# A two-layer graph network: a shorter last block, earlier columns, and another order of two turns between the layers

**Trace summary.** How to read it: one execution, slowest core, us unless ns; L and a number is a source line. 1 busy time by engine, 2 the same in 40 slices (tenths; PEclk the granted TensorE clock), 3 DMA queues, 4 the chain that set the end, 5 groups by cost and what they waited for, 6 DMA issues and landing times.

```text
span 3677.4 us, 100342 instructions
## 1 busy us (share of the span) xinstructions
PE 2745.1 (75%) x14906; PEld 2113.2 (57%) x14907; DVE 2018.9 (55%) x17557; ACT 2059.9 (56%) x15342; POOL 2746.0 (75%) x2976
## 2 busy tenths in 40 slices
PE   6776666666666666666678888888788878878786
PEld 4444444444444444444467777776677767767675
DVE  3145555554555554555446666666666666666564
ACT  3145555555555555555456666666666666666663
POOL 7777777777777777777577777777777777777776
PEclk9889999898999999998758767868777877787777
DMA  5222222222222222222232222222222222222221
GB/s 130 54 54 54 55 55 54 55 56 55 55 54 55 56 54 55 54 55 55 68 94 55 52 52 52 56 53 52 52 56 52 52 55 53 53 52 56 51 57 43
DMA packets 191267, 209.23 MB, mean 57 GB/s; under 512 B 82188, under 2 KB 145060, under 8 KB 191212
## 3 DMA queue, kind: packets, MB, share of 16 engines
q0 software_dynamic: 91520, 140.76, 18.3%
q1 hardware_dynamic: 99692, 67.85, 6.6%
HBM read 198.67 MB, written 9.60 MB: 57 GB/s over the span
## 4 chain that ended last, share of the span: by engine, by line
POOL 57%; issue 23%; PE 8%; DVE 5%; ACT 2%; DVEq 2%; DMA 1%; SPq 1%; POOLq 1%; ACTq 1%
POOL g L707 56%; DVE xgT L479 3%; PE bank L860 2%; PE bank L847 2%; PE bank L836 1%; ACT xgT L479 1%; DVEq L475 1%; PE bank L810 1%; DMA g<-in_x_dram,idx 1%; DVE g L1468 1%; PE bank L802 1%; ACTq L475 0%; PE bank L893 0%; SPq L430 0%; PE bank L894 0%
## 5 line engine op out<-in xcount | busy, mean ns | idle before, releaser
L707 POOL DMA_INDIRECT g<-in_x_dram,idx x1436 | 1356.8, 945 | 438.7 <-issue 436.2
L707 POOL DMA_INDIRECT g<-x_rows,idx x1424 | 1344.2, 944 | 437.0 <-issue 421.7
L479 DVE COPY xgT<-spare 96x4 uint8 x15072 | 1197.6, 196 | 834.7 <-issue 833.0
L479 ACT COPY xgT<-spare 96x4 uint8 x13840 | 1384.9, 189 | 401.1 <-issue 392.3
L847 PE MATMUL bank<-V_s,hT 97*128 97x96 f32 x3136 | 556.9, 348 | 313.0 <-DVE g L1468 307.1
L860 PE MATMUL bank<-onehot,g 128*96 128x80 f32 (+1 forms) x6272 | 768.9, 291 | 4.8 <-DVE aggA L1447 4.8
L860 PEld LDWEIGHTS bank<-onehot,g 128*96 128x96 f32 x6272 | 749.0, 207 | 5.9 <-issue 5.6
L847 PEld LDWEIGHTS bank<-V_s,hT 97*128 97x128 f32 x3136 | 519.9, 256 | 369.5 <-DVE g L1468 231.1
L810 PE MATMUL bank<-g,ident 128*128 128x384 f32 (+1 forms) x784 | 374.0, 562 | 358.2 <-DMA g<-in_x_dram,idx 354.4
L1132 ACT ACTIVATE g<-bank 128x384 f32<-128x384 f32 x392 | 190.4, 486 | 613.0 <-PE bank L810 607.5
L1203 ACT ACTIVATE hT<-bank,cols 96x512 f32<-96x512 f32 x392 | 259.2, 680 | 375.3 <-PE bank L836 356.6
(11 more groups left out here) (115 smaller groups left out, 1372.8 us busy)
## 6 DMA issues: line engine op xcount, KB each, us to landing
gx<-in_x_dram SPq DMA_DIRECT2D x3344, 0.4 KB
gx<-x_rows SPq DMA_DIRECT2D x3072, 0.4 KB
ea<-in_edge_attr_dram SPq DMA_DIRECT2D x196, 128.0 KB
g<-in_x_dram,idx POOLq DMA_INDIRECT x1436
g<-x_rows,idx POOLq DMA_INDIRECT x1424
ea<-in_edge_attr_dram SPq DMA_DIRECT2D x196, 68.0 KB
shared<-in_x_dram SPq DMA_DIRECT2D x25, 187.5 KB
shared<-in_x_dram SPq DMA_DIRECT2D x12, 384.0 KB, 4.0
```

What stands on the lines that cost most here:

```text
L479: last = self.copy(xgT_bytes[:, to:to + 4], xT_bytes[:, ds(col, 4)])
L707: nc.gpsimd.indirect_dma_start(out=g[:, u, j * D:(j + 1) * D], out_offset=None, in_=table[:, :], in_offset=bass.IndirectOffsetOnAxis(ap=id ...
```

**Starting point.**

| what | value |
|---|---|
| time, median of 3 runs | 3679.57 us (3679.22 to 3681.03) |
| profiled execution: its own time / span of its trace | 3679.29 us / 3677.4 us |
| GpSimd busy | 2746.0 us (75%) |
| TensorE busy | 2745.1 us (75%) |
| ScalarE busy / VectorE busy | 2059.9 us (56%) / 2018.9 us (55%) |
| gathers (L707) in the first / second layer | 1,436 / 1,424 |
| granted TensorE clock, mean | 0.831 of full speed |

**Reference program.**

```python
def layer0(x, src, dst, edge_attr, We, be, W1, b1, W2, b2, gamma, beta):
    msg = relu(x[src] + edge_attr @ We + be)
    h = x + segment_sum(msg, dst, num_segments=x.shape[0])
    h = relu(h @ W1 + b1) @ W2 + b2
    h = (h - mean(h, axis=0)) * rsqrt(var(h, axis=0) + 1e-5) * gamma + beta
    return relu(h)

def layer1(x, src, dst, edge_attr, W1, b1, W2, b2, Ws, bs, Wn, bn):
    w = relu(edge_attr @ W1.T + b1) @ W2.T + b2
    agg = segment_sum(w * x[src], dst, num_segments=x.shape[0])
    return relu(x @ Ws.T + bs + agg @ Wn.T + bn)

x = layernorm(x + layer0(x, src, dst, edge_attr_32, ...))
x = layernorm(x + layer1(x, src, dst, edge_attr_17, ...))
```

**Change tried.**

- The last block of each layer keeps four tiles: its lower four are not gathered, not waited for and not summed, and its edge attributes are loaded as four tiles. A mask covers what is not used.
- In the first layer the rounds with columns begin with round 3 in place of round 5; to have `xT` complete by then, three groups of x are turned for each early block in place of two.
- In the second layer 16 columns of the third tile go from VectorE to ScalarE.
- Between the layers TensorE turns chunk c back before it turns the result of chunk c-4.

```diff
-    COL_FROM = (5, 1)
+    COL_FROM = (3, 1)
...
-                  2: ((0, 88, 20), (0, 108, 20)), 3: ((2, 0, 16), (2, 16, 16))}
-    ACT_SECOND = {0: ((1, 64, 20), (2, 112, 16)), 1: ((1, 84, 24), (1, 108, 20)),
-                  2: ((2, 32, 20), (2, 52, 20)), 3: ((2, 72, 20), (2, 92, 20))}
+                  2: ((0, 88, 20), (0, 108, 20)), 3: ((2, 0, 16),)}
+    ACT_SECOND = {0: ((1, 64, 20), (2, 108, 20)), 1: ((1, 84, 24), (1, 108, 20)),
+                  2: ((2, 16, 24), (2, 40, 20)), 3: ((2, 60, 24), (2, 84, 24))}
...
+    XT_STEP = 3
...
-                        if layer == 0 and isinstance(t, int) and XT_SLOTS <= t * RING + u - 1 < XT_LOADS:
-                            load_x(t * RING + u - 1)
+                        if layer == 0 and isinstance(t, int) and XT_SLOTS <= t * RING + u < XT_LOADS:
+                            load_x(t * RING + u)
...
+            def gather(layer, table):
+                with pool.Fori(0, COL_FROM[layer]) as t:
                     for u in range(RING):
...
+                        gather_block(layer, table, t, u, 0, TILES)
+                with pool.Fori(COL_FROM[layer], ROUNDS - 1) as t:
+                    for u in range(RING):
+                        gather_block(layer, table, t, u, 0, TILES - (u in SHORT))
+                for u in range(RING):
+                    gather_block(layer, table, ROUNDS - 1, u, HALF * (u == RING - 1), TILES - (u in SHORT))
...
                 def window(of):
-                    for j in range(TILES):
+                    low = HALF if isinstance(b, int) and b == BLOCKS - 1 else 0
+                    for j in range(low, TILES):
...
                         if isinstance(t, int):
-                            for n in range(2 * (t * RING + u), min(2 * (t * RING + u + 1), XT_GROUPS)):
+                            for n in range(XT_STEP * (t * RING + u), min(XT_STEP * (t * RING + u + 1), XT_GROUPS)):
                                 turn_x(n)
...
             def turn_back(c, u):
 
                 v = u % 2
-                if lag(c, RING):
-                    turn_x1(c - RING, u)
                 pe.wait_ge(z_ready, c + 1)
                 chunk_reuse(pe, y_ready, c)
                 for k in range(KN):
                     last = nc.tensor.transpose(ps_row[v][0:PN, k * D:(k + 1) * D], by_node(z[:, v, :])[:, k, :],
                                                ident[0:D, 0:D])
                 last.then_inc(row_made, 1)
+                if lag(c, RING):
+                    turn_x1(c - RING, u)
```

More of the change, by code:

```diff
@@ L70, in gnn_two_layers_kernel @@
     META = 12
-    SHARED = (BLOCKS * BLOCK - E) // TILES
+    LAST = BLOCK // 2
+    SHARED = ((BLOCKS - 1) * BLOCK + LAST - E) // HALF
+    assert SHARED * HALF == (BLOCKS - 1) * BLOCK + LAST - E and 0 <= SHARED <= P
     ROW_U = RING // 2
@@ L89, in gnn_two_layers_kernel @@
     DVE_SECOND = {0: ((0, 0, 24), (0, 24, 20)), 1: ((0, 44, 24), (0, 68, 20)),
-                  2: ((0, 88, 20), (0, 108, 20)), 3: ((2, 0, 16), (2, 16, 16))}
-    ACT_SECOND = {0: ((1, 64, 20), (2, 112, 16)), 1: ((1, 84, 24), (1, 108, 20)),
-                  2: ((2, 32, 20), (2, 52, 20)), 3: ((2, 72, 20), (2, 92, 20))}
+                  2: ((0, 88, 20), (0, 108, 20)), 3: ((2, 0, 16),)}
+    ACT_SECOND = {0: ((1, 64, 20), (2, 108, 20)), 1: ((1, 84, 24), (1, 108, 20)),
+                  2: ((2, 16, 24), (2, 40, 20)), 3: ((2, 60, 24), (2, 84, 24))}
     XT_TILES = -(-N // P)
     XT_GROUPS = -(-XT_TILES // HALF)
-    XT_ROUNDS = -(-XT_GROUPS // (2 * RING))
+    XT_STEP = 3
+    XT_ROUNDS = -(-XT_GROUPS // (XT_STEP * RING))
+    assert XT_GROUPS <= XT_STEP * ((COL_FROM[0] - 1) * RING + COL_U)
     XT_LOAD = TILES
@@ L119, in gnn_two_layers_kernel @@
                edge_attr_17.rearrange("(r j) f -> r (j f)", j=TILES)]
-    EA_LAST = E // TILES - P
+    ea_last = [edge_attr_32.rearrange("(r j) f -> r (j f)", j=HALF)[E // HALF - P:E // HALF, :],
+               edge_attr_17.rearrange("(r j) f -> r (j f)", j=HALF)[E // HALF - P:E // HALF, :]]
     x1 = nc.dram_tensor("x1_rows", (N, D), f32).ap()
@@ L457, in gathered @@
             full, less = 16 * HALF, 16 * (HALF - 1)
-            before = layer * ROUNDS * full
+            before = layer * (ROUNDS - (u == RING - 1)) * full
             if layer and h == 1 and u in SHORT:
@@ L518, in _ @@
                 sp.dma_start(tB[full:BLK_B - 1, :], v[BLK_A + full:BLOCKS - 1, :]).then_inc(idx_rows_in[2 * n + 1], 16)
-                sp.dma_start(tB[BLK_B - 1:BLK_B, :],
-                             a[E - BLOCK:E].rearrange("(b e) -> b e", e=BLOCK)).then_inc(idx_rows_in[2 * n + 1], 16)
+                for h in range(2):
+                    sp.dma_start(tB[BLK_B - 1:BLK_B, :].rearrange("b (p h j) -> b h p j", h=2, j=HALF)[:, h],
+                                 a[E - LAST:E].rearrange("(b p j) -> b p j", p=P, j=HALF)).then_inc(idx_rows_in[2 * n + 1], 16)
             for m in range(2):
@@ L569, in edges, with load_edges @@
                 sp.reg_mov(loaded, 0)
-                def load_edges(start, u, s):
-                    sp.wait_ge(eaT_made, s + 1)
-                    sp.dma_start(ea[:, u, 0:TILES * F], ea_rows[layer][ds(start, P), :]).then_inc(ea_in[u], 16)
+                def load_edges(t, u):
+                    sp.wait_ge(eaT_made, t * RING + (u + layer * BLOCKS + 1))
+                    if isinstance(t, int) and t * RING + u == BLOCKS - 1:
+                        sp.dma_start(ea[:, u, HALF * F:TILES * F], ea_last[layer]).then_inc(ea_in[u], 16)
+                    else:
+                        sp.dma_start(ea[:, u, 0:TILES * F], ea_rows[layer][ds(t * (RING * P) + u * P, P), :]).then_inc(ea_in[u], 16)
                 def stored_so_far():
@@ L595, in one_round @@
                     for u in range(RING):
-                        last = isinstance(t, int) and t == ROUNDS - 1 and u == RING - 1
-                        load_edges(EA_LAST if last else t * (RING * P) + u * P, u, t * RING + (u + layer * BLOCKS))
+                        load_edges(t, u)
                         if not (isinstance(t, int) and t == 0):
@@ L697, in _, with gather_block @@
             nc.gpsimd.memset(eps_c[:, :], EPS).then_inc(consts_set, 1)
-            def gather(layer, table, first, end, columns):
-                with pool.Fori(first, end) as t:
-                    for u in range(RING):
[L702 to L710, removed]
+            def gather_block(layer, table, t, u, first, end):
+                s = t * RING + (u + layer * BLOCKS)
+                pool.wait_ge(idx_ready, s + 1)
+                pool.wait_ge(agg_made, s + 1)
+                pool.sem_inc(pool_waited, 1)
+                for j in range(first, end):
+                    nc.gpsimd.indirect_dma_start(
+                        out=g[:, u, j * D:(j + 1) * D], out_offset=None, in_=table[:, :],
+                        in_offset=bass.IndirectOffsetOnAxis(ap=idx[:, u, j:j + 1].bitcast(u32), axis=0),
+                    ).then_inc(rows_in[u][j // HALF], 16)
+            def gather(layer, table):
+                with pool.Fori(0, COL_FROM[layer]) as t:
+                    for u in range(RING):
+                        gather_block(layer, table, t, u, 0, TILES)
[4 more added lines that the diff above has]
+                    gather_block(layer, table, ROUNDS - 1, u, HALF * (u == RING - 1), TILES - (u in SHORT))
             def normalize(c, u):
@@ L725, in _ @@
             pool.sem_inc(idx_ready, RING)
-            gather(0, x, 0, COL_FROM[0], False)
-            gather(0, x, COL_FROM[0], ROUNDS, True)
+            gather(0, x)
             each_chunk(pool, normalize)
@@ L731, in _ @@
                 pool.wait_ge(stored[n], STORES[n])
-            gather(1, x1, 0, COL_FROM[1], False)
-            gather(1, x1, COL_FROM[1], ROUNDS, True)
+            gather(1, x1)
         @block.tensor
@@ L808, in add_rows0 @@
                 tiles = HALF - short
-                pe.wait_ge(rows_in[u][h], gathered(0, t, h, u, short))
+                if not (isinstance(t, int) and t * RING + u == BLOCKS - 1 and h == 0):
+                    pe.wait_ge(rows_in[u][h], gathered(0, t, h, u, short))
                 last = nc.tensor.matmul(ps_feat[h][:, 0:tiles * D], ident[:, :], g[:, u, h * HALF * D:(h * HALF + tiles) * D],
@@ L860, in window @@
                         last = nc.tensor.matmul(ps_agg[0:D, 0:wide], g[:, u, j * D:(j + 1) * D], of[:, j, 0:wide],
-                                                start=(j == 0), stop=(j == TILES - 1))
+                                                start=(j == low), stop=(j == TILES - 1))
                     return last
@@ L1224, in take_columns @@
                             act.sem_inc(act_waited, 1)
-                        if tile == 2 and u == 2 and first == 32:
+                        if tile == 2 and u == 2 and first == 16:
                             act.wait_ge(eaT_made, third_turned(r - 1 if isinstance(r, int) else t))
@@ L1305, in _ @@
                 nb = BLK_B if n % 2 else BLK_A
```

(10 more changed lines are left out.)

**Estimate beforehand.** GpSimd's gathers were taken to bound both layers. From 3679.6 us, 12 us fewer for 14 gathers, 1 us more for the third turn of x and 23 us more between the layers gave 3691 us, range 3678 to 3699.

**After the run.** The edit hardly moved the run time (+0.28%).

The changed kernel takes 3689.40 us (median of 9 runs, 3688.68 to 3691.78), the kernel before 3679.86 us (median of 9 runs, 3677.69 to 3681.03). The ratio is 1.0028, with a 95% interval of 1.0019 to 1.0036: slower by 9.5 us. The profiled execution took 3688.86 us, with a span of 3687.0 us.

The account below looks back on a forecast made before the run.

Parts of the forecast that it names:

- six gathers fewer: First layer, two rounds that now take columns: six gathers go, saving 7.5 us, all on the path.
- a third turn of x: First layer, early blocks: the third turn of x per block may delay the start by 1 us.
- four gathers fewer: End of each layer: four gathers go, saving 1 us in the first layer and 3.5 of 5.0 us in the second.
- the order of the turns: Between the layers: the new order adds 24 us over 20 chunks, less about 1 us at the end: 23.
- 16 columns moved: Second layer: moving 16 columns to ScalarE should buy nothing by itself.
- GpSimd's gathers bound the layers: Both layers: GpSimd's gathers are the bound, one second-layer gather costing 1.25 us, with no lasting wait for another engine between.
- The ring: Between the layers: z, turn back, turn and ScalarE's copy run in series, about 3.55 us per chunk against 2.35.
- The strongest case against the forecast: Between the layers: ScalarE's copy doesn't hold the next z; about 2.1 us per chunk, 3663 us; faster by over 0.2%: 0.15.
- the end of the second layer: Second layer's end: four gathers go, counted as 3.5 of 5.0 us saved.

**Why the prediction was right.**

The forecast was 3691 us in a range of 3678 to 3699, slower by 0.3%; 3689.4 us was measured, slower by 0.28%.

**The main cause.** The turn of an older chunk's result was put behind the turn back of the current chunk on TensorE, and that put ScalarE's copy of the result, and behind it ScalarE's next `z` (the chunk's values before they are turned back), at the end of a chain that begins with the current z. A chunk between the layers went from about 2.35 us (4.7 us for two) to 3.52 us (3.60 us at every fourth), and the stretch from the first turn back to just after the last store from 63.70 to 86.26 us: 22.56 us lost. Beside 3678.3 us of the kernel before, the changed kernel with the order alone put back took 3666.2 us, with a stretch of 63.68 us; the kernel before with the order alone changed took 3699.1 us, with a stretch of 86.26 us. With the new order kept and only ScalarE's copy moved behind the next z, the kernel took 3660.5 us, with a stretch of 56.82 us: the loss lies in the two orders together.

The Trainium skill's page "PSUM — Partial Sum Buffer" says in its section "Engine vs sequencer instructions" that the queues of ScalarE, VectorE and GpSimd are strictly first in, first out, and that matmuls start in program order. The traces agree: in the changed kernel ScalarE stood idle 2.06 us before a copy, with the next z behind it in its order, and that z began 0.47 us after the copy did.

**The terms of the sum**, each against the spans of the two profiled executions:

| stretch | forecast us | measured us | read from |
|---|---|---|---|
| first layer up to the last gather of its last block but one: six gathers fewer, a third turn of x | -7.5 + 1 | -6.3 | 1791.11 to 1784.79 |
| from there to the first turn back: four gathers fewer | -1 | -0.7 | 25.00 to 24.26 |
| between the layers: the order of the turns | +23 | +22.6 | 63.70 to 86.26 |
| second layer up to the same gather: 16 columns moved | 0 | +0.3 | 1769.21 to 1769.52 |
| from there to the end: four gathers fewer | -3.5 | -6.2 | 28.38 to 22.17 |
| sum | +12 | +9.6 | 3677.4 to 3687.0 |

- **GpSimd's gathers bound the layers: right.** A gather still costs 1.25 us, and in the second layer the same 1,417 gathers, from the first to the last of the last block but one, took the same time within 0.3 us with 16 columns a round on ScalarE in place of VectorE. The move of the columns alone wasn't run; the reading rests on this stretch of the two traces.
- **The third turn of x for each early block, put at 1 us: right in size by luck.** No turn of x held up a gather. The 96th gather of the first layer began at 127.38 us in place of 126.44, but the 22nd was already as late (35.01 in place of 34.07), before TensorE's first turn of x at 40.1 us, and in between the gathers ran on 1.25 us apart. With the order alone put back, and the same three turns, the 96th began at 126.26 us.
- **The ring: right.** A chunk was forecast to go through z, turn back, turn and copy in series in 3.55 us, from 0.80, 1.05, 1.06 and 0.55 us. In the changed kernel the turn back began 0.86 us after z, the turn 1.03 after that, the copy 1.16 after that and the next z another 0.47: 3.52 us.
- **The strongest case against the forecast fell.** It held that the copy would not hold up the next z and gave 2.1 us for a chunk, 3663 us. That is close to what the kernel does once the copy is moved (2.01 us, 3660.5 us).
- **The term that was mis-sized** is the end of the second layer, forecast at 3.5 us saved "of 5.0", and 6.2 us were. Four gathers of 1.25 us are 5.0, but the last sum is halved too, and was left out. In the chains of the two ends (start us, us, what), of the kernel before and then of the kernel after, it falls from 2.86 us to 0.90, by more than half:

```profile
3649.02 0.94 POOL g L707
...
3657.76 2.52 DMA g<-x_rows,idx
...
3661.31 2.86 PE bank L860 x16
```

```profile
3664.83 2.82 DMA g<-x_rows,idx
...
3668.49 1.99 PE bank L862 x8
3670.49 2.32 PE bank L876 x16
...
3673.30 0.90 PE bank L876 x8
```

From the last gather of the block before (3649.02 and 3664.83) to the end of the last sum 15.15 us pass before and 9.37 after, 5.8 of the 6.2 us. Before, the last block's own last gather at 3657.76 stands in between; after, the chain runs from the earlier block's gather straight through TensorE. Not all of the shorter sum is from fewer tiles: TensorE's granted clock was 0.50 of full speed in the one (3661.31 to 3664.17) and 1.00 in the other (3673.30 to 3674.20). In the kernel before TensorE had stood idle for 4.82 us ahead of that sum; in the kernel after it had been at work since 3668.49 us, but for 0.50 us.

**What to carry to other kernels.**

Where engines run in fixed orders and hand chunks round, write down each engine's order with its lags and follow the arrows until they come back to the start: a ring costs the sum of its parts divided by the number of chunks that it spans. A swap on one engine that breaks a ring over two chunks (4.7 us here) can close one over a single chunk (3.52 us) through another engine's order; the lags of both engines have to be moved together, as with the copy one chunk later, 2.01 us. Busy times don't show this: here the stretch grew by 35% with the same instructions and almost the same busy time. Nor does the engine that a profile names for a wait always show it: GpSimd's waits, put down to the turn here, ended with another result, and the kernel's own waits told which.

**What the runs showed of the hardware.**

- TensorE's granted clock between the layers was 0.50 of full speed, the lower of its two levels (1.2 GHz of 2.4), in the kernel before, the changed one and the one with the later copy alike, with TensorE busy 76%, 60% and 87% of the stretch (48.70 of 63.70, 51.91 of 86.26, 49.16 of 56.82 us). So the difference between them is none of the clock's.
- A turn back of four transposes has 1.23 us in the records after a wait of TensorE (changed kernel) and 1.05 us directly behind another turn (kernel before). The wait alone doesn't decide it: with the later copy most of the earlier turns back have 1.23 us directly behind another turn, and the last twelve have 1.05 to 1.06. What makes the difference wasn't found.
- With the faster chunks the stores became the next limit: from 1825.49 to 1856.24 us the chain of the kernel with the later copy goes from store to GpSimd to store, 8.0 to 8.3 us from one to the next. GpSimd has four buffers and waits for the store of the chunk four before, so that is a ring over four chunks, about 2.05 us for each. A store's line is 5.60 to 6.18 us long, in a stretch that moved 156 GB/s, where the changed kernel moved 103 GB/s.

```profile
1825.49 5.60 DMA x_rows<-shared_f
1831.78 1.24 POOL shared_f L736 x3
...
1833.70 5.70 DMA x_rows<-shared_f
...
1850.06 6.18 DMA x_rows<-shared_f
```
